# First adjacency tile multiplied in raw float32, and its loads spread over two queues

**Profile.** How to read it: one execution, slowest core, us unless ns; L and a number is a source line. 1 busy time by engine, 2 the same in 40 slices (tenths; PEclk the granted TensorE clock), 3 DMA queues, 4 the chain that set the end, 5 groups by cost and what they waited for, 6 DMA issues and landing times.

```text
span 405.6 us, 4694 instructions
## 1 busy us (share of the span) xinstructions
PE 400.7 (99%) x1745; PEld 326.3 (80%) x1745; DVE 241.2 (59%) x318; ACT 184.9 (46%) x187; POOL 0.2 (0%) x4
## 2 busy tenths in 40 slices
PE   8999999999999999999999999999999999999997
PEld 3888888888888888888888888888888888888884
DVE  5999865675666526755367535657266562846533
ACT  6879875244355142541623416335163441536212
POOL 0000000000000000000000000000000000000000
PEclk9999999999999999999999999999999999999999
DMA  8997874724652817338172582635625455440100
GB/s 297 418 408 299 294 278 165 305 104 155 230 181 108 287 75 284 130 118 295 61 301 104 172 293 61 250 115 219 235 103 207 162 200 206 120 194 0 53 2 27
DMA packets 15132, 76.19 MB, mean 188 GB/s; under 512 B 1936, under 2 KB 2192, under 8 KB 7312
## 3 DMA queue, kind: packets, MB, share of 16 engines
q1 hardware_dynamic: 12240, 71.18, 47.5%
q10 hardware_dynamic: 2880, 4.86, 3.6%
HBM read 73.93 MB, written 2.10 MB: 187 GB/s over the span
## 4 chain that ended last, share of the span: by engine, by line
PE 97%; DMA 1%; DVE 0%; SPq 0%; ACT 0%; DVEq 0%; issue 0%
PE acc_x L586 38%; PE acc_h L586 38%; PE layer_ps L586 9%; PE layer_ps L676 8%; PE merge_ps L676 2%; PE layer_ps L618 1%; DMA adj_raw<-adj_first 1%; PE layer_ps L732 1%; ACT adj_hi L247 0%; DVE act_full L567 0%; DVE y_sb L572 0%; PE merge_ps L753 0%; PE spare_ps L737 0%; PE merge_ps L737 0%; PE acc_x L732 0%; SPq L188 0%
## 5 line engine op out<-in xcount | busy, mean ns | idle before, releaser
L403 DVE TENSOR_TENSOR adj_lo<-adj_raw,adj_hi 128x2048 fp32r<-128x2048 f32 x48 | 109.4, 2289 | 61.0 <-ACT adj_hi L237 61.0
L237 ACT ACTIVATE adj_hi<-adj_raw 128x2048 fp32r<-128x2048 f32 x48 | 90.4, 1909 | 27.4 <-issue 25.0
L586 PE MATMUL acc_x<-adj_hi,feat_hi 128*128 128x512 f32 x224 | 87.5, 390 | 0.0
L586 PE MATMUL acc_x<-adj_hi,feat_lo 128*128 128x512 f32 x224 | 87.3, 390 | 0.0
L586 PE MATMUL acc_h<-adj_hi,feat_hi 128*128 128x512 f32 x224 | 87.2, 389 | 0.0
L586 PE MATMUL acc_h<-adj_hi,feat_lo 128*128 128x512 f32 x224 | 87.2, 389 | 0.0
L288 ACT ACTIVATE act_full<-layer_ps,bias 128x512 f32<-128x512 f32 x42 | 28.9, 689 | 101.6 <-PE layer_ps L676 101.4
L586 PE MATMUL acc_h<-adj_lo,feat_hi 128*128 128x512 f32 x224 | 60.1, 390 | 0.0
L586 PE MATMUL acc_x<-adj_lo,feat_hi 128*128 128x512 f32 x224 | 60.0, 389 | 0.0
L410 DVE CAST act_hi<-act_full 128x512 fp32r<-128x512 f32 x56 | 23.7, 423 | 54.8 <-ACT act_full L288 54.8
L586 PEld LDWEIGHTS acc_x<-adj_hi,feat_hi 128*128 128x128 f32 x224 | 42.0, 188 | 9.2
(11 more groups left out here) (75 smaller groups left out, 251.1 us busy)
## 6 DMA issues: line engine op xcount, KB each, us to landing
adj_raw<-adj_tiles SPq DMA_DIRECT2D x61, 1024.0 KB, 4.8
x_raw<-x SPq DMA_DIRECT2D x15, 256.0 KB, 7.0
adj_raw<-adj_next SPq DMA_DIRECT2D x4, 512.0 KB, 7.2
x_res<-x_t ACTq DMA_DIRECT2D x8, 256.0 KB, 3.3
y_t<-y_sb ACTq DMA_DIRECT2D x7, 256.0 KB, 2.7
adj_raw<-adj_first SPq DMA_DIRECT2D x4, 256.0 KB, 4.8
w_raw<-weights_t ACTq DMA_DIRECT2D x1, 512.0 KB, 6.2
x_raw<-x ACTq DMA_DIRECT2D x1, 256.0 KB, 3.6
```

The lines of the kernel that those rows point to most:

```text
L237: act.activation(adj_hi[:, t % RING, :], adj_raw[:, t % RING, :], ACT.Copy).then_inc(adj_hi_done, 1)
L403: dve.tensor_tensor(adj_lo[:, t % RING, :], adj_raw[:, t % RING, :], adj_hi[:, t % RING, :], ALU.subtract).then_inc(adj_lo_done, 1)
L586: mm = pe.matmul(banks[b][:, :], feat[:, b, kb * P:(kb + 1) * P], rows, start=(kb == 0 and not lo_tile and feat is feat_hi), stop=(kb == K ...
```

**Old kernel.**

| what | before |
|---|---|
| time, median of 3 runs | 407.08 us (406.98 to 407.24) |
| time of the profiled execution | 407.35 us |
| its span | 405.6 us |
| TensorE matmuls busy | 400.7 us, 99% of the span |
| VectorE busy | 241.2 us, 59% |
| ScalarE busy | 184.9 us, 46% |
| share of the chain that ended last on TensorE | 97% |
| granted TensorE clock | 0.999 |

**Task.**

```python
h = jnp.maximum(_layernorm(x, axis=-1), 0.0)          # x: 4096 x 128
def _cxin_conv(x, a, eps, W, b):                      # a = adj: 4096 x 4096, for both branches
    ax = a @ x
    h = ax + (1.0 + eps[0]) * ax
    for i in range(3):
        h = jax.nn.relu(h @ W[i].T + b[i])
    return h
out1 = _cxin_conv(h, adj, eps1, W1, b1)
out2 = _cxin_conv(x2, adj, eps2, W2, b2)
return x + jnp.concatenate((out1, out2), axis=1) @ Wm.T + bm
```

**Change tried.** The first tile is no longer split: its four pieces are multiplied as raw float32, by the raw x2 and by the normalized x as it is, eight matmuls in place of 24. ScalarE and VectorE therefore drop the first tile's four roundings and four subtractions; the counts in the semaphores of later tiles go down by one, and the fifth tile's load waits for the use of the first. The x2 and the second to fourth pieces are issued on SP's queue; the first piece, x, and then the second x chunk, the second half of the second tile and the second x2 chunk on ACT's queue. VectorE finishes the LayerNorm steps before it makes the low part of x2. The normalization releases one node block at a time. The warm-up is 8 float32 matmuls of a constant zero, 128 columns each, in place of 10 in bfloat16 with 512 columns, and it waits for no memset; the two fills among the first tile's matmuls are gone.

```diff
-WARM = 10
+WARM = 8
...
+    EARLY_RAW = PIECES[0] - 1
...
-        warm = sb("warm", [P, ROWS], mybir.dt.bfloat16)
+        zeros = nc.const_aps.tensor(0.0, [P, P], F32)
...
@@ -195,7 +195,7 @@
         def _(sp):
             def load_tile(g, t):
 
-                sp.wait_ge(adj_lo_done, g * TILES + (t - RING + 1))
+                sp.wait_ge(adj_lo_done, g * TILES + (t - RING))
                 sp.dma_start(adj_raw[:, t % RING, :], adj_tiles[g, t]).then_inc(adj_landed[t % RING], 16)
 
             def load_x2(c):
@@ -209,16 +209,18 @@
                 sp.dma_start(x_raw[:, c % STAGE, :], x[c]).then_inc(x_landed[c % STAGE], 16)
 
             load_x2(0)
-            for piece in pieces(0):
+            for piece in pieces(0)[1:]:
                 load_piece(sp, 0, *piece)
             for s in range(1, 2 * TILES):
-                if s >= RING:
-                    sp.wait_ge(adj_lo_done, s - RING + 1)
-                for piece in pieces(s):
+                if s == RING:
+                    sp.wait_ge(tile_used, 1)
+                if s > RING:
+                    sp.wait_ge(adj_lo_done, s - RING)
+                for piece in pieces(s)[:1 if s == 1 else None]:
                     load_piece(sp, s, *piece)
-                for c in {1: (1,), 2: (2, 3), 4: (4, 5), 7: (6, 7)}.get(s, ()):
+                for c in {2: (2, 3), 4: (4, 5), 7: (6, 7)}.get(s, ()):
                     load_x(c)
-                if s < TILES:
+                if 2 <= s < TILES:
                     load_x2(s)
             with sp.Fori(2, GROUPS) as g:
                 for t in range(TILES):
...
+            def normalize_first():
+
+                act.wait_ge(shift_done, 1)
+                for k in range(KB_TILE):
+                    cols = slice(k * P, (k + 1) * P)
+                    act.activation(h_full[:, 0, cols], x_raw[:, 0, cols], ACT.Relu, scale=rstd[:, 0, k:k + 1],
+                                   bias=shift[:, 0, k:k + 1]).then_inc(
+                        norm_done if k == KB_TILE - 1 else first_norm_done, 1)
...
+            load_piece(act, 0, *pieces(0)[0])
             act.dma_start(x_raw[:, 0, :], x[0]).then_inc(x_landed[0], 16)
             act.wait_ge(act_scratch_set, 1)
             act.activation(act_scratch[:, 0:1], act_scratch[:, 1:2], ACT.Sqrt)
+            act.dma_start(x_raw[:, 1, :], x[1]).then_inc(x_landed[1], 16)
+            load_piece(act, 1, *pieces(1)[1])
+            act.dma_start(x2_raw[:, 1, :], x2[1]).then_inc(x2_landed[1], 16)
             split_x2(0)
-            split_piece(0, *pieces(0)[0])
-            split_piece(0, *pieces(0)[1])
             root_of_variance(0)
-            split_piece(0, *pieces(0)[2])
-            split_piece(0, *pieces(0)[3])
-            normalize(0, range(KB_TILE // 2))
-            normalize(0, range(KB_TILE // 2, KB_TILE))
+            normalize_first()
             split_piece(1, *pieces(1)[0])
+            root_of_variance(1)
             split_piece(1, *pieces(1)[1])
             split_x2(1)
             split_piece(2, *pieces(2)[0])
-            root_of_variance(1)
             split_piece(2, *pieces(2)[1])
             normalize(1)
             split_h(1)
...
+            def round_first_h():
+                dve.wait_ge(norm_done, 1)
+                dve.tensor_copy(chunk(feat_hi, H, 0), h_full[:, 0, :]).then_inc(first_h_hi_done, 1)
...
-            dve.memset(warm[:, :].bitcast(F32), 0.0).then_inc(warm_set, 1)
             statistics(0)
+            moments(0)
+            deviations(0)
             split_x2(0)
-            moments(0)
-            split_piece(0, *pieces(0)[0])
-            deviations(0)
-            split_piece(0, *pieces(0)[1])
-            split_piece(0, *pieces(0)[2])
-            split_first_h(0)
-            split_piece(0, *pieces(0)[3])
-            split_first_h(1)
+            statistics(1)
+            moments(1)
+            round_first_h()
             split_h(0)
             split_piece(1, *pieces(1)[0])
             split_piece(1, *pieces(1)[1])
-            statistics(1)
-            moments(1)
+            deviations(1)
             split_x2(1)
-            deviations(1)
             split_piece(2, *pieces(2)[0])
             split_piece(2, *pieces(2)[1])
             split_h(1)
...
             def fill():
-                pe.matmul(merge_ps[:, :], warm[:, 0:P], warm[:, :], start=True, stop=True)
+                pe.matmul(merge_ps[:, 0:P], zeros, zeros, start=True, stop=True)
...
             def first_tile():
 
-                def add(b, feat, adj, nodes):
-                    for kb in nodes:
-                        mm = pe.matmul(first_acc[b][:, :], feat[:, b, kb * P:(kb + 1) * P],
-                                       adj[:, 0, kb * ROWS:(kb + 1) * ROWS],
-                                       start=(kb == 0 and feat is feat_hi and adj is adj_hi), stop=False)
-                    return mm
-
-                pe.wait_ge(x2_hi_done, 1)
-                pe.wait_ge(early_hi_done, 1)
-                add(X2, feat_hi, adj_hi, (0,))
-                fill()
...
+                pe.wait_ge(x2_landed[0], 16)
+                for k, _, early in pieces(0):
+                    pe.wait_ge(*((adj_landed[0], 16) if early is None else (early_landed[early], 16)))
+                    pe.matmul(first_acc[X2][:, :], x2_raw[:, 0, k * P:(k + 1) * P], adj_raw[:, 0, k * ROWS:(k + 1) * ROWS],
+                              start=(k == 0), stop=False)
+                for k in range(KB_TILE):
+                    pe.wait_ge(*((norm_done, 1) if k == KB_TILE - 1 else (first_norm_done, k + 1)))
+                    mm = pe.matmul(first_acc[H][:, :], h_full[:, 0, k * P:(k + 1) * P],
+                                   adj_raw[:, 0, k * ROWS:(k + 1) * ROWS], start=(k == 0), stop=False)
+                mm.then_inc(tile_used, 1)
...
-            pe.wait_ge(warm_set, 1)
             for _ in range(WARM):
                 fill()
             first_tile()
```

More of the change, by code:

```diff
@@ L114, in gnn_kernel @@
         act_scratch_set = sem("act_scratch_set")
-        warm_set = sem("warm_set")
         w_landed = sem("w_landed")
@@ L133, in gnn_kernel @@
         norm_done = sem("norm_done")
-        half_norm_done = sem("half_norm_done")
+        first_norm_done = sem("first_norm_done")
         first_h_hi_done = sem("first_h_hi_done")
@@ L257, in root_of_variance, with normalize @@
                 act.activation(root[:, cols], variance[:, cols], ACT.Sqrt).then_inc(root_done, 1)
-            def normalize(c, nodes=range(KB_TILE)):
+            def normalize(c):
                 n = batch_of(c)
@@ L265, in normalize @@
                     act.wait_ge(h_lo_done, c - 1)
-                for k in nodes:
+                for k in range(KB_TILE):
                     cols = slice(k * P, (k + 1) * P)
@@ L270, in normalize @@
                                           scale=rstd[:, n % 2, col], bias=shift[:, n % 2, col])
-                last.then_inc(norm_done if KB_TILE - 1 in nodes else half_norm_done, 1)
+                last.then_inc(norm_done, 1)
+            def normalize_first():
[5 more added lines that the diff above has]
+                        norm_done if k == KB_TILE - 1 else first_norm_done, 1)
             def split_h(c):
@@ L399, in split_tile @@
             def split_tile(g, t):
-                dve.wait_ge(adj_hi_done, g * TILES + (t + 1))
+                dve.wait_ge(adj_hi_done, g * TILES + t)
                 dve.wait_ge(tile_used, g * TILES + (t - RING + 1))
@@ L423, in split_piece @@
                 if early is None:
-                    dve.wait_ge(adj_hi_done, s + 1)
+                    dve.wait_ge(adj_hi_done, s)
                 else:
-                    dve.wait_ge(early_hi_done, early + 1)
+                    dve.wait_ge(early_hi_done, early - EARLY_RAW + 1)
                 if s >= RING:
@@ L472, in deviations @@
                                          in1=rstd[:, n % 2, cols], op0=ALU.mult, op1=ALU.mult).then_inc(shift_done, 1)
[L474 to L477, removed]
+            def round_first_h():
+                dve.wait_ge(norm_done, 1)
+                dve.tensor_copy(chunk(feat_hi, H, 0), h_full[:, 0, :]).then_inc(first_h_hi_done, 1)
             def split_h(c):
-                dve.wait_ge(*((first_h_hi_done, 2) if c == 0 else (h_hi_done, c)))
+                dve.wait_ge(*((first_h_hi_done, 1) if c == 0 else (h_hi_done, c)))
                 dve.tensor_tensor(chunk(feat_lo, H, c), h_full[:, c % 2, :], chunk(feat_hi, H, c),
@@ L597, in first_aggregate @@
                 banks, slot = (first_acc, acc)[g], s % RING
-                if g == 0:
+                if s == 1 or g == 0:
                     pe.wait_ge(x2_hi_done, t + 1)
@@ L601, in first_aggregate @@
                 for k, n, early in pieces(s):
-                    pe.wait_ge(*((adj_hi_done, s + 1) if early is None else (early_hi_done, early + 1)))
+                    pe.wait_ge(*((adj_hi_done, s) if early is None else (early_hi_done, early - EARLY_RAW + 1)))
```

(15 more changed lines are left out.)

**Effect.** About level: a run takes 0.21% more time than it did.

The changed kernel takes 407.83 us (median of 18 runs, 407.47 to 408.44) against 407.01 us before (18 runs): a ratio of 1.0021, 95% interval 1.0013 to 1.0028. It is slower by 0.82 us.

The account below looks back on a forecast made before the run. The prediction took TensorE to bound the kernel from the second adjacency tile to the tail, so only that tile's earlier start counts: 407.08 - 1.05 = 406.0 us, range 405.2 to 407.1.

Parts of the forecast that it names:

- TensorE bounds the kernel from the second tile on: Second adjacency tile to the tail: TensorE busy for all 77.00 us between 23 and 100 us; only its start matters.
- A raw float32 product of 512 columns takes 0.86 us: First tile's products: 0.86 us each, so eight take 6.9 us where 24 took 5.4, losing 1.5 us of TensorE.
- The products start near 4.4 us: First tile: products start on landed data near 4.4 us, since the first piece leaves on ACT's queue at once.
- The last piece lands near 7.3 us: First tile's adjacency loads: second piece near 5.3 us, last near 7.3, so four x2 products end near 8.15.
- the strongest one to slower: Start: x and pieces land 1.5 us later, sharing bandwidth; first node near 9.6, time 407.4 us; slower overall given 0.12.
- x lands near 5.0 us and the nodes start near 7.75: LayerNorm chain: x lands near 5.0 us instead of 4.35; nodes start near 7.75 instead of 8.20, first ready near 8.15.
- The second tile about 1.05 us earlier: Second tile's first matmul, 12.90 us before: about 1.05 us earlier, with a margin for late loads.
- some tenths ahead of need: VectorE at the second tile: its second low part comes some tenths of a us before it is needed.

**Why the prediction was wrong.**

The main cause of the slowdown is that ACT's queue carries three later loads (the second x chunk, the second half of the second tile, the second x2 chunk) at the same time as SP's queue carries the first tile. The last piece of the first tile, which TensorE needs before any later product, then lands at 8.85 us; the four x2 products, 3.4 us of work, last from 4.32 to 10.02 us. With the order of the vector work as before and program ends of equal length, the kernel took 407.81 us with these three loads on ACT's queue (406.99 before, on the same chip) and 406.82 us with them on SP's (407.06 before): 0.82 us more than before in the one case, 0.24 less in the other (the latter within the noise: ratio 0.9994, 0.9985 to 1.0003), so about 1.06 us for the loads. In the traces of two kernels that differ in these loads alone the second tile starts 0.97 us apart. With the two-queue loads alone, put into the kernel before, it took 408.74 us against 407.10.

- TensorE bounds the kernel from the second tile on, so the change is worth what it moves that tile's start: right. The second matmul of the second tile moved from 13.12 to 13.52 us and the span from 405.6 to 406.0.
- A raw float32 product of 512 columns takes 0.86 us: right once TensorE's clock is at its full level: four H products took 3.43 us. For the first products the prediction put the clock at nothing, and that was a gap. With the three loads on SP's queue and four tiny activations added, the clock rose only at 6.70 us, the matmuls before started 0.85 us apart in place of 0.43, and the x2 products took 4.70 us in place of 3.43. In the changed kernel the clock rose at 4.49 us, so it is not the cause of its slowdown.
- The products start near 4.4 us: right, 4.32 us.
- The last piece lands near 7.3 us, so the x2 products end near 8.15: this step failed. The piece landed at 8.85 us and its product began at 8.89. The forecast gave the three later loads no time in the path; but 0.85 MB of them passed on ACT's queue by 8.9 us. With them back on SP's queue the product's weight load, which had waited for the piece, came at 7.14 us: without these loads 7.3 would have been right. The prediction named this way as the strongest one to slower, with 407.4 us, and gave it too little weight; of the two late arrivals it put the first normalized node, at 9.6 us, at the end of the path, but it was the last piece.
- x lands near 5.0 us and the nodes start near 7.75: late by 0.6 to 0.7 us. The statistics began at 5.72 and the nodes at 8.37. This comes from the first piece ahead of x on ACT's queue and not from the three later loads: with these back on SP's queue the statistics still began at 5.64 us, with the first piece back there too at 4.29. It did not decide while the piece was later; with the three loads back on SP's queue it was the node, ready at 8.79 us, that the H products waited for in one trace; in another, with the low clock named above, TensorE itself came later than the node. In the time it shows nothing: 406.82 us with the first piece on ACT's queue, 406.80 with all loads as before.
- The second tile about 1.05 us earlier: also too large for the raw tile by itself. With the loads as before, the old order of the steps and a program's end as long as before, the kernel with the raw tile took 406.80 us against 407.06, ratio 0.9998 (0.9989 to 1.0007): at most a few tenths, and not clear of zero. Two terms were off. The H products there began at 8.89 us and not at 8.15, since the second piece landed at 6.00 and not at 5.3; from then on the three x2 products left (2.84 us) and the four H products (3.43 us) ran back to back. And the start of 12.90 us to which it was compared came from an execution of 407.35 us, 0.34 above the median.
- The moved order on VectorE, which the prediction took to run "some tenths ahead of need", does so only because the second x chunk comes early. With that chunk back on SP's queue it landed at 11.03 us, VectorE stood at its statistics, TensorE waited 1.1 us, and the kernel took 407.97 us.

So of the 0.82 us the three later loads make about +1.06 and the rest of the change about -0.24, which is not clear of zero, and the order of the vector work makes no difference as long as the loads are those of the change (407.81 beside 407.83 us). What stays open is the raw tile's small gain, which these runs do not separate from none, and how it divides between the pieces and the clock: with the same loads, in one trace the first product began at 4.96 us at the low clock, which rose at 5.70, and in another, with the clock up at 4.07, the second piece held TensorE until 6.00.

**What to carry to other kernels.**

In this kernel a second queue did not put loads in order of need, it let two lists run side by side: 0.85 MB of later data on it moved the most urgent piece on the other from near 7.1 to 8.85 us. Put on the second queue only what is needed as early as the head of the first, and keep later data behind it. Before an engine's steps are reordered, look at which load each step waits for, because an early step that waits for late data holds everything behind it. Work that is moved to the first microseconds is not sure to run at the full clock. And for gains of tenths, take the start from several executions, or compare to the execution whose time is the median.

**What was not expected of the hardware.**

The length of ScalarE's program cost as much as the effects under study. In four kernels with the raw tile the tail, from the last `y_sb` step to the end of the span, lasted 3.04 to 3.12 us, in the six other traces 2.70 to 2.77. In these four, and only there, the transfer of the instruction queue that the others have between 380 and 400 us is missing, and one starts when the span is over. Four one-column activations at the idle start of ScalarE put the transfer back and the tail as well, and the time fell from 407.28 to 406.82 us in one kernel and from 407.25 to 406.80 in another. The Trainium skill, page "Runtime: NRT & Kernel Launch", section "Instruction fetch mechanics", calls the cost of crossing a block boundary in the instruction stream mostly hidden. In the middle of the kernel nothing here contradicts it: from the second matmul of the second tile to the last `y_sb` step it is 389.73 to 389.78 us in all eight traces without the wait for `adj_lo`, with the transfer between 380 and 400 us and without it. At the program's end some 0.4 us is not hidden, and the instruction records put it between ScalarE's last branch and the end of its drain (0.53 us against 0.17). Whether ScalarE waits there for instructions, the traces do not show.

TensorE's clock rose at a different time in each execution. In the kernels with the raw tile zeros are multiplied from 0.78 us on, and the traces that record the rise have it at 4.07, 4.49, 5.16, 5.34, 5.70 and 6.70 us. The clock column of the profile's tables does not show it, since nothing is recorded before the rise and the column then reads 1.00; the distance between matmuls does.
